# The first layer's loop of a two-layer graph kernel takes a 21st turn for the second layer's first chunk

### What does this kernel compute?

```python
def reference(x, adj, ...):
    h = relu(layernorm(x))                                  # 10000 x 128
    x = x + relu(adj @ (item_feat @ W_item.T + b_item) + h @ W_user.T + b_user)   # first layer
    h = relu(layernorm(x))                                  # the node rows
    g = relu(adj @ h @ gcn_w + gcn_b)                       # second layer, the same 10000 x 10000 adj
    g = layernorm(g) * ln_g + ln_b
    xz = g @ w_in; xc, z = xz[:, :256], xz[:, 256:]
    u = silu(causal_conv4(xc, conv_w) + conv_b)
    dbc = u @ w_xp                                          # 8 + 16 + 16 columns
    dt = softplus(dbc[:, :8] @ w_dt + b_dt); B, C = dbc[:, 8:24], dbc[:, 24:]
    hst[t] = exp(dt[t] * A) * hst[t-1] + dt[t] * B[t] * u[t]   # 16 states x 256 channels
    y = (hst[t] @ C[t] + u * D_skip) * silu(z)
    return x + y @ w_out
```

### What does the change do?

The first layer's loop runs 21 turns and not 20. The 21st does all 78 tiles of the second layer's chunk 0 with three f32r products each. For that ScalarE rounds the node rows to high parts (`node_high`) and VectorE subtracts for low parts (`node_low`), in 20 pieces of up to 512 columns, written over the item rows' parts: ten pieces in turn 20 (the narrow one), ten in turn 21. The separate round that had the 48 tiles goes, and the first round that is left has no tiles of chunk 0 to do. The last rows of the first layer are finished in the 21st turn, as those of any other chunk. The second layer's weights are loaded after 18 of the 26 groups of that turn, into a part of the second layer's memory that by then no product reads; ScalarE and VectorE split them after the turn. In the code turns count from 0, so that the 21st is c = NC = 20.

```diff
@@ -181,11 +181,12 @@
         hist = [pair(f"hist{k}") for k in range(2)]
         ysum = [pair(f"ysum{k}") for k in range(2)]
 
-        w_in_raw = decay[0][:, :, :].rearrange("p h w -> p (h w)")[:, 0:2 * DI]
-        conv_rep = u[0][:, :, :].rearrange("p h w -> p (h w)").rearrange("p (k d) -> p k d", k=TAPS)
-        w_conv_raw = u[1][:, :, :].rearrange("p h w -> p (h w)").rearrange("p (k d) -> p k d", k=TAPS)
-        w_dt_raw = decay[1][:, 0, 0:DI]
-        dt_signed_w = decay[1][:, 1, 0:DI]
+        raw = b_rep[:, :, :, :].rearrange("p s m w -> p (s m w)")
+        w_in_raw = raw[:, 0:2 * DI]
+        conv_rep = raw[:, 2 * DI:6 * DI].rearrange("p (k d) -> p k d", k=TAPS)
+        w_conv_raw = raw[:, 6 * DI:10 * DI].rearrange("p (k d) -> p k d", k=TAPS)
+        w_dt_raw = raw[:, 10 * DI:11 * DI]
+        dt_signed_w = raw[:, 11 * DI:12 * DI]
 
         def bank(name):
             return ctx.enter_context(nc.psum_tensor(name, [P, CW], F32))
...
@@ -284,13 +287,18 @@
             def at(f):
                 one_round(*[k if 0 <= k < NC else None for k in (f + 1, f, f - 1, f - 2)], f % 2)
 
-            for f in range(-1, NC + 2):
+            for f in range(NC + 2):
                 at(f)
 
         def chunks0(one_chunk):
 
-            for c in range(NC):
+            for c in range(NC + 1):
                 one_chunk(c, c % 2)
+
+        def nodes_at(c, g):
+
+            i = (c - NC + 1) * NG + g
+            return [k for k in range(NC) if i == (6 + 2 * k if k < NC - 1 else NG + 20)]
 
         item_banks = [drive[:, 0, :], drive[:, 1, :]] + c_all
 
...
@@ -364,10 +372,10 @@
                 for g in range(NG):
                     if c < 1 and g in (1, 6, 13):
                         load_feat((0, 1, 6, 13).index(g))
-                    load_adj(0, c, g, par)
+                    load_adj(c // NC, c % NC, g, par)
                     if g == 18 and c >= 1:
                         store_x1(c - 1)
-                    if g == 0:
+                    if g == 0 and c < NC:
                         load_x(c, par)
 
             def store_x1(c):
...
+            sp.wait_ge(x1_stored, (NC + 1) * 16)
 
             def load_x1(t, par):
...
                     load_x1(t, par)
-                if f is not None:
+                if f is not None and f >= 1:
                     for g in range(HEAD_GROUPS, NG):
...
-                if f is None and s is None and t is None:
-                    store_x1(NC - 1)
-                    sp.wait_ge(x1_stored, (NC + 1) * 16)
...
+            pool.wait_ge(group_used, NC * NG + 18)
+            late_weights()
...
+            pool.wait_ge(node_ready, NC)
+            pool.wait_ge(rest_w_ready, 1)
+            spread_rest(node_h[0:REST, FULL * D:(FULL + 1) * D])
...
-                if f is None and s is None and t is None:
-
-                    pool.wait_ge(acc_full, NC)
-                    late_weights()
-                    nc.gpsimd.memset(pick_raw[:, :], 0.0).then_inc(pick_cleared, 1)
...
+            def node_high(k):
+
+                n_ = min(4, FULL - 4 * k)
+                act.wait_ge(node_ready, k + 1)
+                act.wait_ge(group_used, (NC - 1) * NG + min(NG, (4 * k + n_ - 1) // GT + 1))
+                at_ = slice(4 * k * D, (4 * k + n_) * D)
+                nc.scalar.activation(item_hi[:, at_], node_h[:, at_], ACT.Copy).then_inc(node_hi_ready, 1)
+
...
-                    if c >= 1 and g == 20:
+                    if 1 <= c < NC and g == 20:
...
                     split_hi(c, g, w)
+                    for k in nodes_at(c, g):
+                        node_high(k)
...
-                    if g == 5:
+                    if c < NC and g == 5:
                         take_lnv(0, w, user_stat, c + 1).then_inc(user_lnv, 1)
...
+            act.wait_ge(late_weights_in, 16 * 11)
+            nc.scalar.activation(w_z_hi[:, :], w_in_raw[:, DI:], ACT.Copy).then_inc(weights_hi, 1)
+            nc.scalar.activation(dt_signed_w, w_dt_raw, ACT.Identity,
+                                 scale=dt_rule_c[:, 1:2]).then_inc(weights_hi, 1)
+            act.wait_ge(w_conv_ready, 1)
+            nc.scalar.activation(w_conv_hi[:, :, :], w_conv_raw, ACT.Copy).then_inc(weights_hi, 1)
+            act.wait_ge(pick_ready, 1)
+            nc.scalar.activation(pick[:, :], pick_raw[:, :], ACT.Copy).then_inc(pick_rounded, 1)
+            round_rest_w(2)
+
             def decays(c, m, par):
...
             def one_round(a, f, s, t, par):
-                if f is None and s is None and t is None:
-
-                    act.wait_ge(rows_done, NC - 1)
-                    keep_acc(NC - 1, NC - 1, (NC - 1) % 2, aggT).then_inc(acc_read, 1)
-                    take_lnv(1, LASTW, x1_stat, NC).then_inc(x1_lnv, 1)
-                    take_rstd(1, LASTW, x1_lnv, NC).then_inc(x1_rstd, 1)
-                    node_rows(NC - 1)
...
-                    round_rest_w(2)
-                    return
...
+            def node_low(k):
+
+                n_ = min(4, FULL - 4 * k)
+                dve.wait_ge(node_hi_ready, k + 1)
+                at_ = slice(4 * k * D, (4 * k + n_) * D)
+                nc.vector.tensor_tensor(item_lo[:, at_], node_h[:, at_], item_hi[:, at_].bitcast(F32),
+                                        ALU.subtract).then_inc(node_split, 1)
+
...
+                    for k in nodes_at(c, g):
+                        node_low(k)
+                    if c < NC and g == 1:
...
+            dve.wait_ge(late_weights_in, 16 * 11)
+            nc.vector.tensor_tensor(w_conv_raw, w_in_raw[:, None, 0:DI].broadcast_to([P, TAPS, DI]), conv_rep,
+                                    ALU.mult).then_inc(w_conv_ready, 1)
...
+            split_rest_w(2)
...
             def one_round(a, f, s, t, par):
-                if f is None and s is None and t is None:
-                    rows_bias(NC - 1)
-                    rows_x1(NC - 1, (NC - 1) % 2)
-                    rows_stats(NC - 1)
-                    rows_moments(NC - 1)
-                    rows_shift(NC - 1)
-                    dve.wait_ge(node_ready, NC)
-                    dve.wait_ge(x1_stored, (NC + 1) * 16)
-                    dve.wait_ge(late_weights_in, 16 * 11)
-                    nc.vector.tensor_tensor(w_conv_raw, w_in_raw[:, None, 0:DI].broadcast_to([P, TAPS, DI]), conv_rep,
-                                            ALU.mult).then_inc(w_conv_ready, 1)
...
                     cols = slice(t * D, (t + 1) * D)
-                    if layer == 0:
-                        if c == 0 and t % 4 == 0:
+                    if cc <= NC:
+                        if cc == 0 and t % 4 == 0:
                             if t // 4 + 3 < NC:
                                 item_products(t // 4 + 3)
                             pe.wait_ge(item_split, t // 4 + 1)
+                        if cc == NC and t % 4 == 0:
+                            pe.wait_ge(node_split, t // 4 + 1)
                         k = cc * NG + g
...
-                            if c == 0:
-
-                                pe.wait_ge(node_ready, ((g + 1) * GT - 1) // 4 + 1)
                         ins = nc.tensor.matmul(acc[par][:, 0:w], node_h[:, cols], adjb[:, slot, j, 0:w],
                                                start=(t == 0), stop=False)
...
                 w = width(c)
                 for step in range(STEPS):
-                    products(0, c, par, FULL * step // STEPS, FULL * (step + 1) // STEPS)
...
                     c = a if turned else f
-                    if c is None:
+                    if c is None or (not turned and c == 0):
                         return
...
                     tiles(n, 3)
-                    if f is None and s is None and t is None and n == 9:
-                        turn_rows(NC - 1, (NC - 1) % 2)
 
```

More of the change, by code:

```diff
@@ L216, in gnn_mamba @@
         group_used = sem("group_used")
+        node_hi_ready = sem("node_hi_ready")
+        node_split = sem("node_split")
         adj_hi_ready = sem("adj_hi_ready")
@@ L491, in late_weights @@
                                    ).then_inc(late_weights_in, 16)
+            pool.wait_ge(group_used, NC * NG + 18)
+            late_weights()
+            nc.gpsimd.memset(pick_raw[:, :], 0.0).then_inc(pick_cleared, 1)
+            for k in range(2):
+                pool.wait_ge(pick_cleared, k + 1)
+                nc.gpsimd.affine_select(out=pick_raw[:, :], in_=pick_raw[:, :], compare_op=ALU.not_equal,
+                                        fill=1.0, base=-64 * k - 32 - NS, pattern=[[-1, NS]],
+                                        channel_multiplier=1).then_inc(pick_cleared if k < 1 else pick_ready, 1)
+            pool.wait_ge(node_ready, NC)
+            pool.wait_ge(rest_w_ready, 1)
+            spread_rest(node_h[0:REST, FULL * D:(FULL + 1) * D])
             def add_up(c, m, par, f):
@@ L657, in chunk0 @@
                         keep_acc(c - 1, c - 1, 1 - par, aggT).then_inc(acc_read, 1)
-                    if g == 5:
+                    if c < NC and g == 5:
```

(33 more changed lines are left out.)

### What does the profiler show before the change?

The page is one execution under the profiler, slowest core; times in us unless marked ns, Lnnn a source line. Parts: engine busy times, 40 slices in busy tenths (PEclk is TensorE's granted clock), DMA queues, the critical chain, the costliest instruction groups (busy, mean ns, idle before and its releaser), DMA issues. The chain is left out here.

```text
span 2925.2 us, 29606 instructions
## 1 busy us (share of the span) xinstructions
PE 2814.5 (96%) x9875; PEld 1792.4 (61%) x9875; DVE 2589.6 (89%) x2387; ACT 1831.3 (63%) x2489; POOL 932.8 (32%) x480
## 2 busy tenths in 40 slices
PE   8999999999999999999999999999999999999852
PEld 7888888888888887445455555454555545455531
DVE  7888888888888885079999999999999999999998
ACT  6888888888888885145555554555455445555543
POOL 5100000000000001035555555555555555555554
PEclk9999999999999999999999999999999999999975
DMA  9999999999999999788888888888888888888721
GB/s 341 351 374 363 376 376 368 374 377 374 362 376 379 365 374 327 296 307 302 304 295 299 294 293 318 302 302 297 298 295 294 300 317 299 303 295 299 215 83 38
DMA packets 235086, 914.12 MB, mean 313 GB/s; under 512 B 23507, under 2 KB 86069, under 8 KB 234421
## 3 DMA queue, kind: packets, MB, share of 16 engines
q1 hardware_dynamic: 209268, 828.37, 77.2%
q10 hardware_dynamic: 24704, 82.57, 8.9%
q0 software_dynamic: 960, 1.28, 0.1%
HBM read 901.21 MB, written 10.88 MB: 312 GB/s over the span
## 5 line engine op out<-in xcount | busy, mean ns | idle before, releaser
L1174 PE MATMUL acc<-adjb,node_h 128*128 128x512 f32 (+1 forms) x3120 | 1375.8, 584 | 0.0
L937 DVE TENSOR_TENSOR adj_lo<-adjb,adj_hi 128x1536 fp32r<-128x1536 f32 (+1 forms) x520 | 883.7, 1726 | 159.0 <-ACT adj_hi L627 156.9
L1174 PEld LDWEIGHTS acc<-adjb,node_h 128*128 128x128 f32 x3120 | 593.3, 191 | 643.3 <-issue 622.3
L508 POOL TENSOR_TENSOR ysum<-ysum,weighted 128x1024 f32<-128x1024 f32 (+1 forms) x320 | 737.3, 2304 | 648.7 <-DVE weighted L1038 575.7
L627 ACT ACTIVATE adj_hi<-adjb 128x1536 fp32r<-128x1536 f32 (+1 forms) x520 | 745.1, 1451 | 161.0 <-PE acc L1167 87.1
L1023 DVE TENSOR_TENSOR_SCAN hist<-decay,state,drive 128x512 f32<-128x512 f32 (+1 forms) x640 | 765.9, 1238 | 0.1
L701 ACT ACTIVATE decay<-dt,Aneg_c 128x512 f32<-128x512 f32 (+1 forms) x640 | 417.7, 703 | 505.3 <-DVE hist L1023 372.2
L1165 PE MATMUL acc<-adj_hi,item_lo 128*128 128x512 f32 (+1 forms) x1560 | 612.7, 393 | 3.9 <-DVE adj_lo L937 3.8
L1166 PE MATMUL acc<-adj_lo,item_hi 128*128 128x512 f32 (+1 forms) x1560 | 611.9, 392 | 0.0
L1167 PE MATMUL acc<-adj_hi,item_hi 128*128 128x512 f32 (+1 forms) x1560 | 602.0, 386 | 0.0
L1007 DVE TENSOR_TENSOR drive<-dtu,b_rep 128x1024 f32<-128x1024 f32 (+1 forms) x320 | 404.1, 1263 | 31.5 <-DVE hist L1023 1.8
(11 more groups left out here) (146 smaller groups left out, 1769.8 us busy)
## 6 DMA issues: line engine op xcount, KB each, us to landing
adjb<-in_adj_main SPq DMA_DIRECT2D x988, 768.0 KB, 6.0
b_rep<-b_dram ACTq DMA_DIRECT2D x152, 512.0 KB, 5.6
adjb<-in_adj_last SPq DMA_DIRECT2D x52, 408.0 KB, 4.6
x_in<-in_x SPq DMA_DIRECT2D x19, 256.0 KB, 6.6
x_dram<-x_s SPq DMA_DIRECT2D x19, 256.0 KB, 6.7
x_in<-x_dram SPq DMA_DIRECT2D x19, 256.0 KB, 5.3
out_rows<-x_in SPq DMA_DIRECT2D x19, 256.0 KB, 5.1
node_h<-in_featT SPq DMA_DIRECT2D x3, 1280.0 KB, 8.9
```

The costliest lines, as they stand in the source:

```text
L508: nc.gpsimd.tensor_tensor(y, y, weighted[m % 2][:, :, 0:w], ALU.add).then_inc(summed, 1)
L937: nc.vector.tensor_tensor(adj_lo[:, slot, :, 0:w], adjb[:, slot, :, 0:w], adj_hi[:, k % SPLIT, :, 0:w].bitcast(F32), ALU.subtract).then_in ...
L1174: ins = nc.tensor.matmul(acc[par][:, 0:w], node_h[:, cols], adjb[:, slot, j, 0:w], start=(t == 0), stop=False)
```

### How fast was the old version?

| | |
|---|---|
| median of 3 runs | 2926.63 us (2926.55 to 2926.72) |
| the profiled execution: its own time, its span | 2926.97 us, 2925.2 us |
| busy share of the span: PE (TensorE), DVE (VectorE), ACT (ScalarE), POOL (GpSimd) | 96%, 89%, 63%, 32% |
| adj_lo on DVE (first layer), 520 instructions | 883.7 us, mean 1726 ns |
| adj_hi on ACT (first layer), 520 instructions | 745.1 us, mean 1451 ns |
| fp32 products with the node rows (second layer), 3120 records | 1375.8 us |
| scans on DVE (second layer), 640 instructions | 765.9 us |
| HBM read | 901.21 MB |

### Faster or slower?

About level: a run takes 0.23% less time than it did.

| | before | after |
|---|---|---|
| median of 13 runs | 2926.63 us (2926.24 to 2927.97) | 2920.09 us (2917.87 to 2922.55) |
| ratio | | 0.9977 (95% interval 0.9969 to 0.9985) |
| the profiled execution: own time, span | 2926.97, 2925.2 us | 2922.55, 2920.7 us |

The kernel is 6.5 us faster. The profiled execution of after is the slowest of its 13, with 4.4 us gained, so its trace probably shows the losses at their largest.

What follows compares the result with a forecast made beforehand. TensorE was taken to set the pace from the first layer's end until the scans. Chunk 0's sum comes 11.5 us earlier, the weights take some back, and everything behind moves by about 10 us: 2917 us, from 2911 to 2923.

Steps and rivals of the forecast that it cites:

- The turns: End of first layer: new full turn takes 57.5 us, narrow turn grows about 2.5 us with ScalarE its limit.
- The start: End of the narrow turn in the kernel before, from which the new full turn was counted: about 1145.8 us.
- The 57 us behind the full turn: A full turn of the first layer moves 26 groups and a rest, about 21 MB at 364 GB/s: 57 us.
- The 0.84 us for an fp32 tile: Chunk 0's sum before: 71 records in 30 us, two for a tile, make 0.84 us a tile.
- The weights: Behind the 21st turn: loads issued within 7.5 us, last landing 9 us later, near 1205; split 3.5 us, copy near 1208.5.
- The step that failed: Behind chunk 0's sum: the next product ends near 1210, everything after keeps its order and moves by about 10 us.

### Why was the prediction right, and which terms were off?

The forecast was 2917 us in 2911 to 2923; 2920.09 was measured, 6.5 us under the kernel before (ratio 0.9977, 0.9969 to 0.9985), where 9.6 had been forecast.

**The main cause of the outcome is the cheaper tile.** Where the layers meet, TensorE was busy without a break in the kernel before while the others stood almost still. The tile of 128 x 512 took 0.86 us in fp32 (18 tiles in 15.45 us, from start to start) and takes 0.69 in f32r, three products of 0.23 us. For 78 tiles that is some 13 us, and the sum of chunk 0 went from 68.8 us to 56.8. With the 21st turn kept but its products in plain fp32, it took 68.8 us again and the kernel 2927.42 us, beside 2927.33 for the kernel before. The Trainium skill ("FP8 and Floating Point Precision", "TensorE Precision Notes") has a true fp32 product as four passes through the array. In this trace 0.86 us is 3.7 times 0.23, near four and a little under it.

**The turns.** The step was: the new full turn takes 57.5 us, and the narrow one grows by 2.5, since ScalarE is its limit. Measured: the full turn's last product, the fp32 one that ends the sum, starts after 56.8 us and ends after 58.0; the narrow turn grew from 35.1 to 38.1, with ScalarE busy for 36.4 of 37.6 us. Without the node parts the narrow turn took 35.3 us. The start was off too: I put the end of the narrow turn before at 1145.8, and it was 1146.96. So the sum was complete 9.3 us earlier and not 11.5. The 57 us behind the full turn came from 21 MB at 364 GB/s; 26 groups of 768 KB are 20.4 MB, and a full turn of the first layer took 56.7 us in the trace of before. The 0.84 us for an fp32 tile came from 71 records counted in a window of 30 us, and such a count takes in records that lie only partly in the window. No record of these products is missing: 3120 are two for each of 78 tiles in 20 chunks.

**The weights.** The step was: they take something back, with all loads issued within 7.5 us and landed 9 us later, near 1205, and the copy of the sum near 1208.5, 3.0 us behind the sum. The mechanism was right, the size too small: the loads were complete at 1207.8 and the copy started at 1211.67, 4.1 us behind the sum. The group that releases the loads was used 2 us later than I had put it. Behind it the issue took 12.6 us (1189.94 to 1202.53) and not 7.5, and the last load landed after 5.2 us and not 9: two errors that cancel for the most part, which is luck. I had taken the issue time from a trace in which VectorE was idle; beside the split of the groups one POOL subtraction took 5.06 us and not 0.47. What the forecast did not have is that the copy also waits for the rest rows of the nodes, which POOL loads behind the weights: of the 4.1 us, ScalarE rounded weights for 2.4 and then waited 1.27 for those rows. With all loads four groups later the kernel took 2929.35 us; with the small loads eight groups earlier, 2918.45 us, with the copy at 1208.15.

**The step that failed** is the last one: "Everything behind it has the same order and moves by about 10 us." The forecast priced no idle time of TensorE at that place and no lower clock. (Its own times leave just under 1 us: three tiles of 2.7 us behind a sum at 1205.5, and a copy of 0.6 us from 1208.5.) There were 2.15 us, and behind them the granted clock was 0.69 and then 0.89 in two stretches of 4 us (means of the time at the lower level, 1.2 GHz, and at the upper, 2.4 GHz), so that the next eight records, four fp32 products, took 5.13 us against 3.43. That is 1.7 us, and makes 5.2 us gained at the first scan in the profiled run, of 9.3. With the small loads early there was no idle time, a granted clock of 1.00, and 8.8 us gained at the first scan, 1.0 of which was there before the narrow turn began (0.25 in the changed kernel).

**What stays open.** The profiled run gained 4.4 us and the median run 6.5. The others may have had the weights a little earlier or less of the low clock, but no trace of a faster run was taken. The spread does not show it either: 4.7 us in 13 runs of the changed kernel and 1.9 in 6 with the small loads early, but also 3.0 in 10 with the fp32 turn, whose profiled run had no low clock there. How much of POOL's slow subtraction reached the kernel's time is not shown: from the first weight load's issue to ScalarE's first rounding it took 17.4 us with the subtraction of 5.06 us, 16.0 with one of 0.74 (without the node parts), and 14.7 and 15.9 with 0.47 (fp32 turn, loads four groups later), so the difference was 1.4 to 2.8 us between those runs, where the subtraction itself differs by 4.3 to 4.6. And in the new turn TensorE (busy 59.76 of 60 us) and DMA (share 1.01) are both full; which of them sets its length was not tested.

### What carries over to other kernels?

When a stretch has only TensorE busy and the other engines idle, a split into f32r parts on those engines can pay there; take the time of a tile from the distance between starts on both sides. When a stage is made shorter, look at what was hidden behind it: here ScalarE had been done with the weights 31 us ahead of the copy, now they came last, and a wait of 4 us took back almost half of what the products gave. Take the durations of such work from a stretch with the neighbours that it will have, since POOL's small subtraction was ten times as long beside a busy VectorE.

### What did the runs show of the hardware?

- A POOL subtraction of 128 x 128 took 0.47 us with VectorE idle, and 5.06, 1.60 and 0.74 us beside VectorE's subtractions of two SBUF operands. The one of 5.06 us ended 0.3 us behind the end of an unbroken row of three of them; in the one of 0.74 us VectorE was idle for 0.12.
- TensorE's idle time of 2.15 us was followed by granted clocks of 0.69 and 0.89 in the next two 4 us stretches; one of 7.54 us by 0.66 over 7 us. In the first the clock was still 1.00 while TensorE stood idle and fell when it worked again, to 0.50 from 1214; in the second it was at 0.50 while TensorE was still idle. The eight records behind them took nearly the same, 5.13 and 5.11 us, against 3.43 at full clock. Where the first front product followed without idle time (before, and with the small loads early), the clock stayed at 1.00.
- Taking the node parts off ScalarE and VectorE did not make the full turn shorter (58.6 us, against 56.8 to 57.8 with them): ScalarE waited 9.9 us for groups from DMA, against 8.3 with them.
